# Four layers of attention and eight experts: experts on the routed rows alone

## The edit

Each layer sorts its rows by expert. Every row is written twice (once for each of its two experts, with its destination and weight beside it) into a region of its expert in DRAM, by indirect transfers of GpSimd. Tiles of 128 slots (23 per layer, `NT`) are loaded back, turned, multiplied by the weights of the expert whose number TensorE reads into a register, weighted, and written to DRAM at their destinations; two halves are then loaded and added to the rows. Weights of a whole layer lie in SBUF, loaded while the layer before ends. Products are fp32, but the first product of layer 2 stays in three fp32r parts. In layers 1 to 3 routing goes in two groups of four tiles, the first beside the end of attention. Small attention multiplies in strips of 32 rows (scores) and 32 columns (values), queries are made at once for all rows, and the value bias is folded into the output bias. The keys of layer 2 are made in layer 1, one half before its experts and one after.

```diff
+NT = E + (2 * N - E) // P
...
 # SyncE, each layer
+                sp.wait_ge(s["scattered"], 16 * 2 * T * (l + 1))
+                sp.wait_ge(s["map_ready"], l + 1)
+                for j in range(NT):
+                    r = j % XR
+                    if l or j >= XR:
+                        sp.wait_ge(s["x_taken"], l * NT + max(0, j - XR + 1))
+                    at = sp.value_load(row_i[0:1, j:j + 1], min_val=0, max_val=E * REGION)
+                    sp.dma_start(xt[r][:, :], xs[bass.ds(at, P), :]).then_inc(tile_loaded[r], 16)
+                for r in range(YR):
+                    sp.wait_ge(y_sent[r], 16 * used(YR, l + 1, r))
+                for h in range(2):
+                    half = slice(h * T // 2, (h + 1) * T // 2)
+                    sp.dma_start(yb[:, half, :, :].rearrange("p t k d -> p (t k d)"),
+                                 ys.rearrange("(p h n) d -> p h (n d)", p=P, h=2)[:, h, :]
+                                 ).then_inc(yb_loaded[h], 16)
+                if l + 1 < LAYERS:
+                    load_weights(l + 1)
...
 # GpSimd
+                for g in range(GROUPS[l]):
+                    pool.wait_ge(s["copy_ready"], GROUP_BASE[l] + g + 1)
+                    pool.wait_ge(s["slots_ready"], GROUP_BASE[l] + g + 1)
+                    for t in members(l, g):
+                        for k in range(2):
+                            pool.indirect_dma_start(
+                                xs, bass.IndirectOffsetOnAxis(slot_i[:, 2 * t + k:2 * t + k + 1], 0), XM[:, t, k, :], None
+                            ).then_inc(s["scattered"], 16)
+                for j in range(NT):
+                    r = j % YR
+                    pool.wait_ge(s["yo_ready"], l * NT + j + 1)
+                    pool.indirect_dma_start(
+                        ys, bass.IndirectOffsetOnAxis(dest_i[:, j:j + 1], 0), yo[r][:, :], None,
+                        bounds_check=2 * N - 1, oob_is_err=False).then_inc(y_sent[r], 16)
...
 # TensorE, small attention
+                    for b in range(2):
+                        at = t * P + b * S
+                        for g in range(4):
+                            rows = slice(32 * g, 32 * g + 32)
+                            mm = pe.matmul(psG[b * S:(b + 1) * S, g, 0:heads * S], xnT[rows, at:at + S],
+                                           km_small[rows, t % 4, b * heads * S:(b + 1) * heads * S],
+                                           start=True, stop=(l == 3), skip_group_check=True)
...
 # TensorE, experts
+                def find_expert(j):
+                    where[j] = pe.value_load(expert_i[0:1, j:j + 1], min_val=0, max_val=E - 1)
...
+                        else:
+                            mm = pe.matmul(o, xT[j % 3][:, :], weights(j, a, z), start=True, stop=True,
+                                           skip_group_check=True)
...
+                    for k in range(KT[l]):
+                        mm = pe.matmul(o, hT[j % 3][:, k * P:(k + 1) * P],
+                                       weights(j, UPW[l] + k * P, UPW[l] + (k + 1) * P),
+                                       start=(k == 0 and l != 2), stop=(k == KT[l] - 1), skip_group_check=True)
+                    mm.then_inc(s["y_done"], 1)
...
+                for i in range(NT + 2):
+                    if i + 2 < NT:
+                        turn_input(i + 2)
+                    if i + 1 < NT:
+                        up(i + 1)
+                    if i + 2 < NT:
+                        find_expert(i + 2)
+                    if i >= 2:
+                        down(i - 2)
+                    if i < NT:
+                        turn_hidden(i)
```

More of the change, by code:

```diff
@@ L49 @@
 Q_SCALE3 = 16 ** -0.5
-PAIR = {8: 2 * 8 + 2, 16: 2 * 16}
 HIDDEN = [256, 352, 512, 192]
[L54 to L60, removed]
-RING = 4
[L62 to L66, removed]
+NT = E + (2 * N - E) // P
+REGION = N
+ROWS = E * REGION + P
+XW = D + 2
+DEST, GAIN = D, D + 1
+SKIP = 4096.0
+KT = [-(-h // P) for h in HIDDEN]
+UPW = [2 * HIDDEN[0], 2 * HIDDEN[1], HIDDEN[2], 2 * HIDDEN[3]]
+PW = [UPW[l] + P * KT[l] for l in range(LAYERS)]
+PARTS = [1, 2, 1, 1]
+UNITS = [NT * sum(PARTS[:l]) for l in range(LAYERS)]
+MADE = [HIDDEN[0], 0, 0, 0]
+PACK = [PW[l] - MADE[l] for l in range(LAYERS)]
+BIAS = HIDDEN[2] + D
+RING = 4
+XR = 5
+GROUPS = [1, 2, 2, 2]
+GROUP_BASE = [sum(GROUPS[:l]) for l in range(LAYERS)]
+YR = 4
+KEY_BANKS = [0, 1, 2, 3, 6, 7, 0, 1]
 CONSTS, PARAMS = {}, {}
@@ L77, in columns @@
     return at
-N_CONST = columns(CONSTS, [("ident", P), ("hmask8", 16), ("hmask16", 8),
-                           ("upper", 64), ("limit", E), ("before", P), ("bsel", P), ("half", 2)])
+N_CONST = columns(CONSTS, [("ident", P), ("hmask8", 4), ("hmask16", 2),
+                           ("upper", 64), ("limit", E), ("choice", 2 * E), ("before", P), ("bsel", P), ("den8", 64), ("den16", 32),
+                           ("region", E), ("blocks", E), ("upto", E * E), ("tile", NT), ("expert", E),
+                           ("row", 1), ("dest", 2 * T)])
 N_PARAM = columns(PARAMS, [("w0", 4 * P), ("bq0", 1), ("bk0", 1), ("bv0", 1),
@@ L150, in build @@
[L150 to L160, removed]
+        km_small = km[:, :, :].rearrange("p b n -> p (b n)").rearrange("p (r n) -> p r n", r=4)
@@ new lines, in build @@
+        with ExitStack() as attn:
+            diff = sb("diff", [P, 1024], within=attn)
+            gated = sb("gated", [P, 512], within=attn)
+            probs = sb("probs", [P, 2, 1024], within=attn)
+            prob, pnorm = probs[:, 0, :], probs[:, 1, :]
+            act_s = [probs[:, i // 2, (i % 2) * HALF:(i % 2 + 1) * HALF] for i in range(4)]
+            mx = sb("mx", [P, 16], within=attn)
+            sm = sb("sm", [P, 2, 16], within=attn)
+            probT = sb("probT", [P, 8, P], within=attn)
+            rden = sb("rden", [P, P], within=attn)
+            oT = sb("oT", [P, 8, P], within=attn)
+            qt2 = sb("qt2", [P, 8, P], within=attn)
+            scratch = probT[:, :, :].rearrange("p j q -> p (j q)")
+            pick, slot_p, gain_p = (scratch[:, i * 128:(i + 1) * 128].rearrange("p (t k e) -> p t k e", k=2, e=E)
+                                    for i in range(3))
+            cmpt, cmpw, cmpc, here = (scratch[:, i * NT * E:(i + 1) * NT * E].rearrange("p (j e) -> p j e", e=E)
+                                      for i in range(4))
+            va2 = sb("va2", [P, 2, 8, 64], within=attn)
+            cmp_all = [oT[:, 4 * i:4 * i + 4, :].rearrange("p j q -> p (j q)")
+                       .rearrange("p (t a b) -> p t a b", a=E, b=E) for i in range(2)]
+            cmp_half = [gated[:, 256 * i:256 * i + 256].rearrange("p (t a b) -> p t a b", a=E, b=E) for i in range(2)]
@@ new lines, in build @@
+        with ExitStack() as ffn:
+            xt = [sb(f"xt{r}", [P, XW], within=ffn) for r in range(XR)]
+            xT = [sb(f"xT{r}", [P, P], within=ffn) for r in range(3)]
+            xhi = [sb(f"xhi{r}", [P, P], F32R, within=ffn) for r in range(3)]
+            xlo = [sb(f"xlo{r}", [P, P], F32R, within=ffn) for r in range(3)]
+            gs = sb("gs", [P, 2, 512], within=ffn)
+            hT = [sb(f"hT{r}", [P, 4 * P], within=ffn) for r in range(3)]
+            gain_t = sb("gain_t", [P, NT], within=ffn)
+            yo = [sb(f"yo{r}", [P, P], within=ffn) for r in range(YR)]
+            yb = sb("yb", [P, T, 2, D], within=ffn)
@@ L220, in tile, with steps @@
             return ap[:, bass.ds(t * P, P)]
-        def steps(eng, body):
+        def steps(body):
             body(None, None, 0, 1)
             body(None, 0, 1, 2)
-            body(0, 1, 2, 3)
-            with eng.Fori(3, T - 1) as i:
+            for i in range(2, T - 1):
                 body(i - 2, i - 1, i, i + 1)
@@ L253, in _ @@
             sp.dma_start(wid[:, 0:2048], wb).then_inc(s["load_wb"], 16)
-            for l in range(LAYERS):
[L255 to L279, removed]
+            sp.dma_start(b2w[:, :], bias2).then_inc(s["load_bias"], 16)
@@ new lines, in load_weights @@
+            def load_weights(l):
+                W = WB[:, 0:E * PW[l]].rearrange("p (e n) -> p e n", e=E)
+                for e in range(E):
+                    sp.dma_start(W[:, e, MADE[l]:PW[l]], packs[l][e, :, :]).then_inc(s["w_loaded"], 16)
+            load_weights(0)
+            sp.wait_ge(s["zeros_ready"], 2)
+            sp.dma_start(xs.rearrange("(p r) c -> p (r c)", p=P).rearrange("p (a n) -> p a n", a=13),
+                         zero.unsqueeze(1).to_broadcast([P, 13, ROWS // P * XW // 13])
+                         ).then_inc(s["xs_zeroed"], 16)
@@ new lines, in value_bias @@
+            def value_bias(l):
+                if l == 0:
+                    pe.wait_ge(s["load_par"], 16)
+                pairs = [(PARAMS["bv2"][0] + j, wid[:, 3072 + j * P:3072 + (j + 1) * P]) for j in range(8)] if l == 2 \
+                    else [(PARAMS[f"bv{l}"][0], attn_w(l, 3))]
+                for a, w in pairs:
```

(248 more changed lines are left out.)

1179 lines of the change are left out of this document (494 added, 685 removed).

## What the kernel has to compute

```python
# layer l: x += attention(norm(x), ctx);  x += experts(norm(x))
# attention: 16, 16, 16, 8 heads of 8, 8, 64, 16; layers 0, 1 masked, layer 3 multiplies scores by a gate
scores = einsum('bhqd,bhkd->bhqk', q, k) * scale
out = einsum('bhqk,bhkd->bhqd', softmax(scores), v) @ Wo + bo
# experts, hidden widths 256, 352, 512, 192, two of eight per row
h = silu(x @ W1[e]) * (x @ W3[e])      # layers 0, 1, 3 (layer 0: W1 = W_B W_A)
h = relu(x @ w1[e] + b1[e])            # layer 2
x += sum over the two experts e of weight[e] * (h @ W2[e])   # (+ b2[e] in layer 2)
# layer 3: at most 512 rows per expert, later ones are dropped
```

## Baseline

| stretch (us of the span) | length us | TensorE busy us | VectorE busy us | granted clock |
|---|---|---|---|---|
| start, 0 to 18 | 18 | 8.75 | 9.86 | 1.00 |
| attention 0, 18 to 84 | 66 | 61.88 | 41.39 | 0.82 |
| routing 0, 84 to 112 | 28 | 19.40 | 19.06 | 0.79 |
| attention 1, 201 to 268 | 67 | 57.38 | 45.24 | 0.84 |
| routing 1, 268 to 292 | 24 | 19.74 | 15.58 | 0.59 |
| attention 2, 426 to 552 | 126 | 108.80 | 84.15 | 0.93 |
| routing 2, 552 to 575 | 23 | 18.67 | 15.44 | 0.66 |
| attention 3, 697 to 770 | 73 | 55.61 | 52.82 | 0.60 |
| routing 3, 770 to 792 | 22 | 15.99 | 13.27 | 0.66 |

### One profiled run, no edit

The page is one execution under the profiler, slowest core; times in us unless marked ns, Lnnn a source line. Parts: engine busy times, 40 slices in busy tenths (PEclk is TensorE's granted clock), DMA queues, the critical chain, the costliest instruction groups (busy, mean ns, idle before and its releaser), DMA issues.

```text
span 884.0 us, 12380 instructions
## 1 busy us (share of the span) xinstructions
PE 742.8 (84%) x3922; PEld 526.9 (60%) x3922; DVE 659.1 (75%) x1194; ACT 363.2 (41%) x673; POOL 248.1 (28%) x189
## 2 busy tenths in 40 slices
PE   5998699998976978878699986888688988579987
PEld 3466366563665756656578865666566645455554
DVE  4675689976866888886677773688989678668885
ACT  3343544454432434435133442456556622224344
POOL 5761324426651122330100021122422044112221
PEclk9797799998975989999799998689989956569999
DMA  5000000130010010010000000001001000100000
GB/s 222 1 0 1 24 13 24 38 122 0 1 50 1 0 52 26 25 31 18 1 2 1 0 1 1 1 24 49 24 24 40 15 1 0 30 1 15 30 15 24
DMA packets 6134, 20.92 MB, mean 24 GB/s; under 512 B 688, under 2 KB 820, under 8 KB 5708
## 3 DMA queue, kind: packets, MB, share of 16 engines
q1 hardware_dynamic: 5948, 19.86, 6.9%
q10 hardware_dynamic: 144, 0.52, 0.1%
HBM read 19.86 MB, written 0.52 MB: 23 GB/s over the span
## 4 chain that ended last, share of the span: by engine, by line
PE 65%; DVE 19%; issue 10%; ACT 4%; DMA 1%; DVEq 0%; SPq 0%; ACTq 0%
PE PS L702 12%; PE PS L703 9%; PE PS L704 9%; PE PS L444 5%; PE PS L476 5%; DVE hlo L1403 4%; PE PS L464 3%; PE PS L585 2%; PE PS L537 2%; PE PS L594 2%; PE PS L696 2%; PE PS L558 2%; PE PS L547 2%; DVE km L1393 1%; PE PS L448 1%
## 5 line engine op out<-in xcount | busy, mean ns | idle before, releaser
L1403 DVE TENSOR_TENSOR hlo<-km,hhi 128x512 fp32r<-128x512 f32 (+2 forms) x176 | 150.4, 854 | 0.4
L361 POOL TENSOR_TENSOR whi<-pack,one 128x512 fp32r<-128x512 f32 (+3 forms) x32 | 50.8, 1587 | 324.0 <-PE PS L704 302.3
L991 ACT ACTIVATE probs<-PS 128x512 f32<-128x512 f32 (+2 forms) x112 | 66.8, 597 | 161.0 <-PE PS L704 161.0
L1001 ACT ACTIVATE hhi<-km 128x512 fp32r<-128x512 f32 (+2 forms) x176 | 109.7, 623 | 38.5 <-DVE km L1393 38.5
L1393 DVE TENSOR_TENSOR km<-probs,PS 128x512 f32<-128x512 f32 (+2 forms) x112 | 76.4, 682 | 51.0 <-ACT probs L991 51.0
L318 POOL TENSOR_TENSOR km<-kt,con 128x512 f32<-128x512 f32 x80 | 83.5, 1071 | 106.4 <-PE PS L448 29.9
L702 PE MATMUL PS<-hhi,whi 128*128 128x512 f32 (+2 forms) x176 | 81.1, 461 | 37.4 <-DVE hlo L1403 37.4
L702 PE MATMUL PS<-xhi,whi 128*128 128x512 f32 x176 | 76.1, 433 | 15.5 <-DVE km L1393 15.5
L702 PEld LDWEIGHTS PS<-hhi,whi 128*128 128x128 f32 (+2 forms) x176 | 34.8, 198 | 73.7 <-DVE hlo L1403 58.4
L704 PE MATMUL PS<-xhi,wlo 128*128 128x512 f32 x176 | 72.9, 414 | 0.0
L703 PE MATMUL PS<-xlo,whi 128*128 128x512 f32 x176 | 72.8, 414 | 0.0
(11 more groups left out here) (178 smaller groups left out, 1385.3 us busy)
## 6 DMA issues: line engine op xcount, KB each, us to landing
pack<-in_pack SPq DMA_DIRECT2D x8, 544.0 KB, 3.6
pack<-in_pack SPq DMA_DIRECT2D x8, 514.0 KB, 3.5
pack<-in_pack SPq DMA_DIRECT2D x8, 320.0 KB, 2.9
pack<-in_pack SPq DMA_DIRECT2D x8, 256.0 KB, 2.7
wid<-in_wide SPq DMA_DIRECT2D x1, 2048.0 KB, 8.0
par<-in_params SPq DMA_DIRECT2D x1, 1373.5 KB, 7.7
wid<-in_wb SPq DMA_DIRECT2D x1, 1024.0 KB, 10.0
kq<-in_ctxT ACTq DMA_DIRECT2D x1, 512.0 KB, 5.0
```

The source lines that it names most:

```text
L361: ins = pool.tensor_tensor(whi[u][:, M:M + W], pack[u][:, 0:W], one[:, :].to_broadcast([P, W]), ALU.mult)
L991: a = act.activation(dst, src, ACT.Silu)
L1001: act.activation(hhi[k % RING][0:m, :], hid[k % RING][0:m, :], ACT.Copy).then_inc(s["hhi_done"], 1)
L1403: dve.tensor_tensor(hlo[k % RING][0:m, :], hid[k % RING][0:m, :], hhi[k % RING][0:m, :].bitcast(F32), ALU.subtract).then_inc(s["h_done"], 1)
```

## Forecast, written ahead of the run

The prediction took the old expert stages to be bound by TensorE's work. It summed 877 - 65 (experts) - 15 (routing) - 60 (attention) = 737 us, lowered to 730 for ramps counted twice, range 640 to 810.

## Timing with the edit

Faster: a run takes 20.0% less time than it did.

The changed kernel takes 701.7 us (median of three, 698.32 to 703.09) against 877.1: 0.8005 of the time before, 95% interval 0.7933 to 0.8078. An execution that took over 1.5% longer than the fastest of its kernel is left out of the ratio, here the 888.6 us of the kernel before. The profiled executions have spans of 884.0 and 699.9 us, 184 us apart, where the medians lie 175 us apart.

What follows compares the result with a forecast made beforehand.

Steps and rivals of the forecast that it cites:

- what lies around the tiles: Expert stages: scattering rows, first gather, drain and reload of results would take 27 us a layer, 108 us in all.
- Three sums: Savings taken from 877 us: 65 us in the experts, 15 us in routing, 60 us in attention.
- Experts: Expert stages of all layers: 437 us would become about 372, with 264 us for tiles and 108 us around them.
- the size of a tile: TensorE in the experts: 9.1 us for one tile of each layer, plus 0.6 us a tile for register read and waits.
- Where the old stages ended: Old expert stages were taken as 89 + 134 + 122 + 92 = 437 us before the change.
- Bound by TensorE's work: Old expert stages: TensorE busy in 83 to 91% of each, so its work was said to bind them.
- Attention: About 17 us off each of layers 0 and 1, little in layer 3, 24 us off layer 2; 60 us in the sum.
- The small step: Small attention: a step of about 6 us would shrink until VectorE's maximum and subtraction bind near 4.2 us.
- Routing: Half of three routings would move beside attention, 15 us off.
- Rival that did not come: Tiles wait in turn for gather, register read and copies; TensorE stays at lower clock: about 900 us; slower by over 2% 0.06.

## Review

### Why the prediction was right, and which terms were off

The main cause: the experts work on 23 tiles of 128 rows instead of 1024 rows for each of eight experts, the equal of 64 tiles, and TensorE's products per tile set the pace. The experts' stretches fell from 482 to 345 us, 137 of the 184 us between the profiled spans. The run with 31 tiles instead of 23 took 60.4 us more, 7.6 us for one more tile in each of the four layers, with TensorE busy 20.00 us of 20.00. The form of the work did not become cheaper: before, TensorE was busy 409 us in these stretches, which is 6.4 us for one tile of each layer (409 / 64; 482 / 64 = 7.5 with all that lies around); now one tile of each layer takes 8.14 us, with what lies around the tiles on top. So the gain lies in the number of tiles.

The prediction was 730 us, with a range of 640 to 810; 701.7 came. Its direction and mechanism held. Three sums were made, and two were off in opposite ways, so that part of the nearness is luck:

- **Experts: a gain of 65 us forecast, 137 measured.** The step that failed is the size of a tile. The prediction put TensorE's work at 9.1 us for one tile of each layer and added 0.6 us a tile for reading the expert's number and for waits: 11.5 us, 264 in all. The tiles follow each other at 8.14 us, and 209 us pass from first tile to last, 187 for 23 steady tiles and 22 for the slower first and last ones. There is no stall to add: with every tile's register read in it TensorE's time shows no gap (20.00 us of 20.00), the kernel lets gathers run up to five tiles ahead, and the other engines are busy at most 12.8 of 20 us. The products themselves are shorter than their records, since the next starts before one has ended: in layer 2 three records of 0.48, 0.39 and 0.40 us start 0.31 and 0.24 us apart. On the other side, what lies around the tiles was put too low, 108 us against 135.
- **Where the old stages ended.** The prediction set its expert time against 437 us, from the first product to a rounded end; from the end of routing to the next layer's first transpose the same stages were 482 us. Some 45 us, about 39 of them between the end of routing and the first product, were thus never counted on the old side, though the new side's scatter, drain and reload were.
- **Bound by TensorE's work, said of the kernel before.** True only in part. In layer 2's experts VectorE was busy 121 of 141 us with the old splitting, and TensorE waited 20 us for it in 115 us of that stage. Routed rows cut both engines' work, VectorE's from 393 to 133 us. In the new kernel one fp32 product in place of three split ones in layer 2 changed nothing that could be measured (704.2 against 701.7 us); what the splitting cost the kernel before was not run by itself.
- **Attention: a gain of 60 us forecast, about 58 measured.** From a layer's start to the last addition of attention the times fell by 14.6, 15.6, 24.3 and 3.3 us, where for layers 1 to 3 the run is taken in which all routing follows attention, so that routing is kept out. The small step is 4.23 us, as forecast (near 4.2), and VectorE is what binds it. The strips matter because their products run at the same time: with all score products in one strip eight of them took 2.85 us instead of 0.69 at the same granted clock, and the kernel took 56 us more, about 35 of them for these products (an estimate, 16 steps of 2.16 us); the rest stands beside steps in which the granted clock fell to 0.50, and was not taken apart by a run.
- **Routing: a gain of 15 us forecast, about 11 us longer measured.** Putting the first group beside attention is worth 16.3 us: the kernel's span grew by that when it was routed after attention. The total is near the forecast, but not by its reason: half a routing in each of three layers is some 5 us each, and from layer start to last slots the group won 1.1, 9.7 and 6.4 us. But the new routing itself, two groups one after the other with ranks and slots, takes 27.2, 26.0 and 26.9 us in layers 1 to 3 when nothing overlaps it, where the old one took 17.4, 16.5 and 19; that is 27 us more, and the overlap gives back 16 of them. The prediction moved half of a routing that it took to be the old one. The overlap is far from free: in layer 1 it held the end of attention up by 12.1 us, because VectorE does both, one after the other.

Rival that did not come: that every tile would wait in turn and TensorE stay at its lower clock, about 900 us. The granted clock was 1.00 in the middle of all four expert stages. It did fall in places between, where TensorE has little to do: 0.63 in layer 0's scatter (TensorE busy 2.05 of 24.5 us), 0.50 in layer 0's last additions and the norm after them (1.99 of 9.5 us) and in layer 1's routing (6.97 of 17.6 us).

The Trainium skill (TensorE: Matmul & The Clock Gate, the section "Why this matters for your kernels") says that products in different groups of 32 rows run at once, and gives 3.07 times for four of them. The rows here agree in kind: 2.85 against 0.69 us is 4.1 times, with products whose outputs also lie in two halves.

What stays open: whether all rows through all experts in the new form would take the estimated 310 us more (41 more tiles at 7.6 us) was not run, and the 135 us around the tiles were read from the trace, not taken apart by runs.

### What to carry to other kernels

When work is cut by routing, price three parts apart: the steady pace of a tile by the starts of its products on the engine that binds, the fixed ends of each stage (here 34 us a layer, scatter, first gather, drain, reload), and the preparation that makes the routing possible. Stalls per tile need not be added where loads run several tiles ahead. Work put beside another stage is only free if the engine that it needs is not the one that binds there.

### What the runs showed of the hardware

- An indirect transfer of 128 rows of 520 bytes occupied GpSimd 0.97 us, with 0.30 us to the next, and landed 2.28 us after its start; sixteen in a row took 20 us in layer 0.
- Three fp32r products of 512 columns and one fp32 product of 512 columns cost TensorE nearly the same: the next product came after 0.87 and 0.95 us.
- Eight small products in four strips took 0.69 us, in one strip 2.85 us, both at a granted clock of 1.00 (2.4 GHz). In the stretch from 40 to 60 us the granted clock was 0.51, its lower level (1.2 GHz), with one strip, where TensorE's records cover 19.30 us of 20, and 0.98 with four strips, where they cover 15.16.
- A reciprocal of 128 x 128 elements read from PSUM took VectorE 0.96 us, where a multiplication or addition of the same size took 0.29.
